# An adaLN transformer block on eight cores: the last head's c and a_hi against two square passes, and the second gate's diagonal against the last join

## The diff under test

ScalarE's c (`lower_half`) and a_hi (`result_hi`) of the last head are written ahead of the looks at tiles 5 and 6. On VectorE the second gate's diagonal is written ahead of the last join. No operation is added or taken away, and no wait is changed.

```diff
@@ ScalarE, behind the loop over the heads
+            lower_half(H - 1)
+            result_hi(PAIRS - 1)
             look(EARLY + 1)
             look(EARLY + 2)
-            lower_half(H - 1)
-            result_hi(PAIRS - 1)
@@ VectorE, behind the loop over the heads
             group_look(0)
+            diagonal(1)
             join_halves(H - 1)
-            diagonal(1)
```

## The computation

```python
mod = (silu(c) @ wmod).reshape(8, 6, 1, 512)
sa, ca, ga, sb, cb, gb = (mod[:, i] for i in range(6))
ga = (2 * (ga >= 0) - 1) * maximum(abs(ga), 0.25)      # gb likewise
h = layernorm(x) * (1 + ca) + sa
q, k, v = h @ Wq + bq, h @ Wk + bk, h @ Wv + bv        # 8 heads of 64
weights = softmax(q @ k.T / sqrt(8))                   # per head, 512 x 512
x = x + ga * ((weights @ v) @ Wo + bo)
h = layernorm(x) * (1 + cb) + sb
gate = silu(h @ ((wq_gate - 128) * s_gate).T)          # hidden size 1408
up = h @ ((wq_up - 128) * s_up).T
x = x + gb * ((gate * up) @ ((wq_down - 128) * s_down).T)
```

## Where the time went without the edit

| | |
|---|---|
| time, median of 3 runs (lowest to highest) | 207.3 us (207.09 to 207.41) |
| span of the profiled execution, slowest core (core 1) | 206.2 us |
| spans of cores 0 to 7 | 205.5, 206.2, 205.4, 202.5, 205.0, 205.6, 202.4, 204.4 us |
| mean granted clock of cores 0 to 7 | 0.953, 0.954, 0.961, 0.978, 0.966, 0.956, 0.985, 0.969 |
| busy share on core 1 | PE 90%, DVE 67%, ACT 58%, POOL 41% |

### Profiler output for the unedited kernel

How to read it: one execution, slowest core, us unless ns; L and a number is a source line. 1 busy time by engine, 2 the same in 40 slices (tenths; PEclk the granted TensorE clock), 3 DMA queues, 4 the chain that set the end, 5 groups by cost and what they waited for, 6 DMA issues and landing times.

```text
span 206.2 us, 2784 instructions; the slowest of 8 cores (202.4 to 206.2 us)
## 1 busy us (share of the span) xinstructions
PE 185.3 (90%) x994; PEld 154.0 (75%) x994; DVE 139.1 (67%) x251; ACT 119.8 (58%) x222; POOL 84.1 (41%) x83
## 2 busy tenths in 40 slices
PE   6939879999999999899999949999999999999940
PEld 6929768888887887567576836889998788889920
DVE  1688598869789866799788445788634444345590
ACT  3000869872269589999996951666577565424200
POOL 5149624396063988579697931121100000000050
PEclk9975999999999999999999985999999999999995
DMA  3999999340682699999980000000000000000014
GB/s 75 276 336 295 313 335 298 116 105 2 159 254 96 155 195 267 239 310 321 311 293 2 3 0 0 3 0 0 3 0 2 0 3 0 0 0 0 3 65 148
DMA packets 10898, 25.68 MB, mean 125 GB/s; under 512 B 1280, under 2 KB 1280, under 8 KB 10880
## 3 DMA queue, kind: packets, MB, share of 16 engines
q1 hardware_dynamic: 10880, 25.45, 42.0%
HBM read 20.47 MB, written 1.05 MB: 104 GB/s over the span
## 4 chain that ended last, share of the span: by engine, by line
PE 56%; DVE 16%; ACT 15%; issue 4%; DMA 4%; SPq 1%; POOL 1%; DVEq 0%; ACTq 0%
PE banks L803 11%; PE banks L502 10%; PE banks L578 5%; PE banks L552 5%; ACT square_out L948 4%; DMA wmod_stage<-wmod 4%; PE banks L597 3%; PE banks L822 3%; PE banks L828 3%; PE banks L538 3%; PE banks L539 2%; ACT pr L910 2%; ACT w_ff L955 2%; PE banks L561 2%; PE banks L512 2%
## 5 line engine op out<-in xcount | busy, mean ns | idle before, releaser
L1528 POOL TENSOR_TENSOR pr<-pr,rinv 128x512 f32<-128x512 f32 x30 | 32.1, 1092 | 19.6 <-DVE rinv L1197 19.3
L803 PE MATMUL banks<-h_lo,w_ff 128*128 128x256 f32 (+1 forms) x136 | 26.2, 315 | 0.4 <-DVE h_lo L1403 0.4
L803 PE MATMUL banks<-h_hi,w_ff 128*128 128x256 f32 (+1 forms) x136 | 26.2, 315 | 0.1
L910 ACT ACTIVATE pr<-banks,negmax 128x512 f32<-128x512 f32 x32 | 22.0, 696 | 3.4 <-DVE negmax L1192 3.2
L1201 DVE TENSOR_TENSOR pt_lo<-banks,pt_hi 128x512 fp32r<-128x512 f32 x32 | 20.9, 684 | 4.3 <-ACT pt_hi L916 4.3
L1638 POOL TENSOR_TENSOR xr<-xr,t 128x512 f32<-128x512 f32 x2 | 2.6, 1333 | 51.8 <-DVE t L1440 51.8
L803 PEld LDWEIGHTS banks<-h_hi,w_ff 128*128 128x128 f32 x136 | 21.0, 190 | 2.8 <-issue 0.5
L803 PEld LDWEIGHTS banks<-h_lo,w_ff 128*128 128x128 f32 x136 | 20.7, 190 | 2.2 <-DVE h_lo L1403 0.6
L916 ACT ACTIVATE pt_hi<-banks 128x512 fp32r<-128x512 f32 x32 | 18.8, 607 | 5.0 <-PE banks L552 5.0
L1449 DVE SCALAR_TENSOR_TENSOR a_sb<-tanh_sb,banks 128x256 f32<-128x256 f32 (+1 forms) x17 | 8.5, 499 | 18.3 <-ACT tanh_sb L1070 17.8
L552 PEld LDWEIGHTS banks<-ident,pr 128*128 128x128 f32 x128 | 14.3, 140 | 6.9 <-DVE pt_lo L1201 5.1
(11 more groups left out here) (151 smaller groups left out, 408.6 us busy)
## 6 DMA issues: line engine op xcount, KB each, us to landing
w_raw<-w_ffn SPq DMA_DIRECT2D x11, 768.0 KB, 10.8
wmod_stage<-wmod SPq DMA_DIRECT2D x4, 1024.0 KB, 15.5
wmod_stage<-wmod SPq DMA_DIRECT2D x4, 512.0 KB, 9.4
kt<-k_hi SPq DMA_DIRECT2D x12, 128.0 KB, 2.4
xr<-x SPq DMA_DIRECT2D x4, 256.0 KB, 4.9
wq_stage<-w_q SPq DMA_DIRECT2D x2, 512.0 KB, 12.4
wk_stage<-w_k SPq DMA_DIRECT2D x2, 512.0 KB, 15.0
wv_stage<-w_v SPq DMA_DIRECT2D x2, 512.0 KB, 14.1
```

Of the source, the lines that this page charges most:

```text
L803: mm = pe.matmul(bank, lhs, (h2_lo if part == 1 else h2_hi)[:, k, t0:t1], start=(n == 0), stop=(n == KT * parts - 1))
L910: act.activation(pr[:, h % 2, st, :], SC[st], ACT.Exp, bias=negmax[:, h % 2, st:st + 1], scale=1.0, accum_out=ssum[:, h % 2, st:st + 1]).t ...
L1528: pool.tensor_tensor(row_, row_, rinv[:, h % 2, st:st + 1].to_broadcast([P, S]), ALU.mult)\
```

## Forecast, written ahead of the run

It took the kernel to be bound, where changed, by the chain making the last head's result, with PE waiting for a_lo. Core 1's 2.83 us wait plus 2.33 us clock loss gave 207.3 - 5.2 = 202.1 us, range 201.1 to 203.9.

## On the chip

New time over old: 0.9921, so faster.

| | before | after |
|---|---|---|
| time, median (lowest to highest) | 207.22 us (206.85 to 207.43), 6 runs | 206.38 us (204.39 to 206.45), 5 runs |
| ratio to before, 95% interval | | 0.9921 (0.9898 to 0.9945) |
| profiled execution: its time, span of the slowest core | span 206.2 us | 206.39 us, span 204.5 us |
| spans of the other cores | 202.4 to 205.6 us | 199.6 to 203.5 us |

The change is a gain of 0.8%, a third of the 2.5% that was forecast. The five times lie in two groups, 204.4 to 204.6 and 206.4 to 206.5 us. A launch's time is 1.7 to 2.0 us above its slowest core's span in every execution that has both; so the span of 206.2 us before stands for a launch of about 208.0 us, an estimate.

The account below looks back on a forecast made before the run.

Parts of the forecast that it names:

- That TensorE stood idle for 2.83 us because ScalarE did two looks: Before the last head's a_lo: c moves ahead of both looks, 3.3 us earlier, so TensorE's wait of 2.83 us goes entirely.
- That moving the diagonal takes at most some tenths: On VectorE before the last join: moving the diagonal takes at most some tenths out of a chain that then has slack.
- That the wait costs a second time, by TensorE's clock: After the wait on core 1: granted clock 0.50 from 124 to 128 us; keeping the clock saves another 2.33 us.
- That from the first matmul on a_lo to the turn of the normalised rows a core at full clock takes 5.64 us: From a_lo's first matmul to the normalised rows' turn: core 6 took 5.64 us at full clock, core 1 took 7.97.
- That the looks, now later, hardly delay the gate's copy: On ScalarE: looks run until about 122.5 us, when the second gate's rows leave PE; copies behind them hardly wait.
- The sum, 207.3 - 5.2: Whole kernel: core 1 sets the time and saves 2.83 + 2.33 = 5.16 us, giving 202.1 us.
- The way to slower, a fall of the clock in the feed-forward stretch: Feed-forward stretch: some 12 us at half clock cost 6 us, giving about 208 us; slower by over 0.2%, chance 0.02.

## Afterwards

### Why the forecast went the right way and was far too large

The main cause of the measured outcome: ScalarE's earlier c and a_hi take TensorE's wait for a_lo (the last operand that it needs) away, but the second gate's diagonal, moved ahead of VectorE's join, now meets GpSimd's work, and on some cores it takes 4.2 us instead of 0.87 and gives most of the wait back. The chip's time is that of the slowest core, and in the traced execution of the changed kernel the two cores with the long diagonal, 0 and 1, had the longest spans, 203.5 and 204.5 us against 199.6 to 201.5 us. With GpSimd held until the diagonal is done, the ratio to the kernel before was 0.9836; with VectorE held so that GpSimd goes first it was 0.9965; left to chance, as in the change, 0.9921. Which cores lost in the changed kernel's other executions is not known; that none did in the two of 204.4 and 204.6 us would fit, and is not shown.

- That TensorE stood idle for 2.83 us because ScalarE did two looks (square passes over weight tiles) before c, and that c could come 3.3 us earlier: right. On core 1, c started 0.18 us behind the flag's turn (TensorE's last small matmul before the wait) in the kernel before and 3.12 us ahead of it in the changed one. With ScalarE's operations moved and the diagonal left where it was, the wait shrank to 1.16 to 1.19 us and the kernel took 0.9882 of the time before.
- That moving the diagonal takes at most some tenths, out of a chain that then has slack: this is the step that failed. In the kernel before its four operations took 0.87 us, but GpSimd was idle then. In its new place it took 0.86 us on six cores and 4.19 to 4.21 us on two, where each of three operations waited out one GpSimd operation of 1.28 to 1.55 us. The join came 3 us after c, and TensorE waited 2.41 to 2.44 us. The timeline before showed GpSimd busy from 114.94 to 120.39 us on core 1, right where the diagonal and a_lo were to go; what was missed is that an operation's length depends on its neighbour. Core 1 of the kernel before:

```profile
114.94 2.94 POOL L1579 TENSOR_SCALAR w_ff<-w_raw 128x1536 fp32r<-128x1536 int32 x2
...
117.85 2.54 POOL L1554 TENSOR_TENSOR xr<-xr,bo_bc 128x512 f32<-128x512 f32 x2
...
121.65 0.87 DVE L1267 TENSOR_SCALAR gate_diag<-ident,gate_col 128x128 f32<-128x128 f32 x4
```

- That the wait costs a second time, by TensorE's clock: right in kind. The clock fell on core 0 of the changed kernel (0.79 between 124 and 128 us, after a wait of 2.44 us) and not on core 1 (1.00, after 2.41 us); with GpSimd forced ahead it fell on six cores of eight, after waits of 2.55 to 2.56 us, and not on the two with 2.52 and 2.53 us. In the kernel before two cores kept it after 2.83 and 2.87 us, so the length of the wait alone does not decide. In the runs with waits of 1.2 us or less it fell on no core here.
- That from the first matmul on a_lo to the turn of the normalised rows a core at full clock takes 5.64 us: right. The changed kernel has 130.01 - 124.38 = 5.63 us on core 1.
- That the looks, now later, hardly delay the gate's copy: right. ScalarE still waited for TensorE there, 0.20 us on core 1 and 0.86 to 1.69 us on the others.
- The sum, 207.3 - 5.2: mis-sized beside the cause above. It took the saving of the core that had been hurt most, 5.16 us, off the median time, though that core's span of 206.2 us stands, by estimate, for a launch of about 208.0 us (spans are 1.7 to 2.0 us short of their launch), so 0.7 us of it were not in the median. Even with the diagonal always short the ratio was 0.9836, which is 203.9 us out of the forecast's 207.3, a saving of 3.4 us. Which core ends last is also a matter of how late it comes: in the changed kernel the flag's turn stood between 119.47 and 121.70 us on the eight cores. On a core with a short diagonal, from the flag's turn to the end, the sum had been good: 206.2 - 5.16 - 120.08 = 81.0 us forecast for core 1, 80.3 to 80.9 us measured with the diagonal kept clear. But core 0 of the kernel before had the flag's turn 1.05 us later than core 1, at 121.13 us; with the same 81.0 us from there it ends at 202.1 us, which is a launch of 203.8 to 204.1 us, an estimate close to the 203.9. The sum followed the core that ended last before, and not the one that would end last behind the change.
- The way to slower, a fall of the clock in the feed-forward stretch: not seen. All eight cores of the changed kernel have a granted clock of 1.00 from 132 to 192 us, and core 1 from 120 to 197 us.

Of the forecast 5.2 us out of 207.3, then, 1.6 us came (0.9921), 1.8 us went to the race for the diagonal (0.9921 against 0.9836), and 1.8 us were never there on the slowest core. What stays open is why one core loses the race and another wins. In the changed kernel GpSimd's tile starts 0.08 and 0.09 us behind the first diagonal operation on the two cores that lose and 0.06 to 0.07 us on the six that win; with the diagonal alone moved, losers (0.06 to 0.08 us) and winners (0.05 to 0.07 us) overlap, so the gap alone does not decide it.

### What to carry to other kernels

Before you move a VectorE operation into an idle place, look at what GpSimd runs in that place: a short operation can there cost a whole GpSimd operation, and several in a row one each. The duration in the trace is that of the old neighbourhood. Where such a meeting is on the path, hold GpSimd by a semaphore until the short work is done (here one wait turned a gain of 0.8% into 1.6%); and take a saving from the cores' spread, not from the one core that the profile shows.

### What the runs showed of the hardware

- Some VectorE operations and GpSimd operations exclude each other. The diagonal's operation (one input in SBUF, 128x128 float32) took 0.27 us alone and 1.32 to 1.51 us beside GpSimd; a_lo (two inputs in SBUF) took 0.69 us alone and 1.35 to 1.59 us beside the bias additions. The other way round GpSimd's weight tile took 2.14 us in place of 1.49. The Trainium skill, page "SBUF — State Buffer", section "SBUF: two separate sides", calls it an exclusive lock on a port pair that VectorE and GpSimd share, held for a whole instruction. The trace agrees: on core 1 of the changed kernel each blocked operation of the diagonal ends within 0.1 us of a GpSimd one.
- Not all of VectorE is held. On the same core the join of the head before, which reads a PSUM bank, took its usual 0.74 us at 117.24 us inside a GpSimd tile, and the small reduction at 117.91 us took its usual 0.14 us.
- Who goes first is not settled by the recorded starts alone: on core 3 of the changed kernel GpSimd's tile is recorded from 116.19 us, yet the diagonal operation that starts at 116.31 us goes ahead of it in 0.28 us. The 2.14 us of the tile, 0.65 more than its 1.49, show that a recorded duration contains the wait.
- The same program split its own cores: two of eight lost the race in the changed kernel and three of eight with the diagonal alone moved, with nothing different in their lists.
